# Scan states written over their drives in one ring, B rows read from PSUM, and steps*x made by GpSimd

### Which function is being tuned?

```python
xz = einsum('bsd,ed->bse', rmsnorm(h, norm_w), ip_w)
xi, z = split(xz, 2)
xi = silu(conv(xi, cw) + cb)
dt, Bm, Cm = split(einsum('bse,fe->bsf', xi, xp_w), [DR, DR + DS])
dt = softplus(einsum('bsr,er->bse', dt, dtp_w) + dtp_b)
dA = exp(dt[..., None] * A)
dBu = dt[..., None] * Bm[:, :, None, :] * xi[..., None]      # the "drives"
# step over t, for each of 16 states:
h = dA * h + dBu
y = sum over states of h * C
y = (y + xi * Dp) * silu(z)
h_stream = h_stream + einsum('bse,de->bsd', y, op_w)
```

### What does the change do?

Drives are written into a ring of 16 state tiles, and the scan writes its result over them in place. Column 0 of each tile is set by GpSimd, four states at a time: to the last column of the same tile, or to zero when a layer ends. ScalarE no longer copies first columns. After the decays of state `g`, ScalarE copies the B row of state `g + 2` into unused columns of the same PSUM buffer, and VectorE makes the drive of `g + 2` from there just before the scan of `g`. The decays and the copy share one semaphore step. GpSimd no longer waits for drives before its product with C, and makes steps*x from the third chunk on. The normalised stream gets two buffers, and the slots are new. `POOL_STATES` is empty, so GpSimd makes no drives.

```diff
-PAIRED = (0, 5, 6, 7, )
+DRIVE_LEAD = 2
+POOL_STATES = ()
-READS_AT = {2: [("cv", 1, 0), ("cv", 1, 1)], 3: [("xp", 1, 0)], 6: [("dt", 1, 0), ("dt", 1, 1)],
-            8: [("z", 1, 0)], 9: [("z", 1, 1)], 11: [("out", -1, 0), ("ms", 2, 0)],
-            14: [("xi", 2, 0)], 15: [("xi", 2, 1)]}
+READS_AT = {2: [('cv', 1, 0), ('cv', 1, 1)], 4: [('xp', 1, 0)], 5: [('dt', 1, 0), ('dt', 1, 1)],
+            8: [('out', -1, 0)], 9: [('ms', 2, 0), ('z', 1, 0)], 12: [('z', 1, 1), ('xi', 2, 1)], 15: [('xi', 2, 0)]}
-DTX_SLOT = 8
-NORM_SLOT = 13
+POOL_DTX_SLOT = 7
+NORM_SLOT = 10
...
-        U = sb("drives", [P, NUB, KI * SW])
-        H = sb("states", [P, NHB, KI * SW])
-        HP = sb("states_between_chunks", [P, DS, KI])
+        H = sb("drives_and_states", [P, DS, KI * SW])
+        def b_copy(g):
+            return DAR[:, g % NDA, KI * SW:KI * SW + TM]
...
 # ScalarE, decays(n, s)
-                    if s % 2 == 0:
-                        if c:
-                            act.wait_ge(s_kept, ((n // NCH * (NCH - 1) + c - 1) * DS + s) // KEEP + 1)
-                        firsts = U[:, g % NUB:g % NUB + 2, :].rearrange("p b (c t) -> p b c t", c=KI)[:, :, :, 0]
-                        act.activation(firsts, HP[:, s:s + 2, :] if c else HZ[:, :, :], ACT.Copy)
                     for k in range(KI):
                         ins = act.activation(scanned(DAR[:, g % NDA, :], n)[:, k, 1:1 + length], ...
+                    ahead = g + DRIVE_LEAD
+                    if b_in_psum(ahead):
+                        act.wait_ge(s_bc[ahead % NBB], 16 * (ahead // NBB + 1))
+                        ins = act.activation(b_copy(g), BC[:, ahead % NBB, 0, 0:length], ACT.Copy)
                     ins.then_inc(s_da, 1)
...
 # GpSimd
+                def steps_times_x(n):
+                    for i in range(KI2):
+                        work.when_taken(pool, ("cv", n, i))
+                        work.when_taken(pool, ("dt", n, i))
+                    pool.wait_ge(s_u, vector_drives((n - 1) * DS))
+                    pool.tensor_tensor(DTX[:, n % 2, :], DT[:, n % 2, :], XS[:, n % 2, :], ALU.mult).then_inc(s_dtx, 1)
...
                     pool.wait_ge(s_scan, g + 1)
-                    pool.wait_ge(s_u, drives_before_scan(g + 1))
...
+                    if g % KEEP == KEEP - 1 and n + 1 < NU:
+                        pool.wait_ge(s_hc, g + 1)
+                        held = scanned_states(g % DS - KEEP + 1, g % DS + 1)
+                        if n % NCH < NCH - 1:
+                            pool.tensor_copy(held[:, :, :, 0], held[:, :, :, TM]).then_inc(s_kept, 1)
+                        else:
+                            pool.memset(held[:, :, :, 0], 0.0).then_inc(s_kept, 1)
+                    if g % DS == POOL_DTX_SLOT and 2 <= n + 1 < NU:
+                        steps_times_x(n + 1)
...
 # VectorE
                 def drive(n, s):
-                    wait(dve, s_scan, g - NUB + 1)
-                    dve.wait_ge(s_bc[g % NBB], 16 * (g // NBB + 1))
+                    wait(dve, s_kept, (g - DS) // KEEP + 1)
+                    if b_in_psum(g):
+                        dve.wait_ge(s_da, g - DRIVE_LEAD + 1)
+                        b = b_copy(g - DRIVE_LEAD)
+                    else:
+                        dve.wait_ge(s_bc[g % NBB], 16 * (g // NBB + 1))
+                        b = BC[:, g % NBB, 0, 0:length]
...
                 def scan(n, s):
-                    wait(dve, s_hc, (g - NHB) // KEEP * KEEP + KEEP)
-                    dve.tensor_tensor_scan(H[:, g % NHB, 0:w], DAR[:, g % NDA, 0:w], U[:, g % NUB, 0:w], 0.0,
+                    dve.tensor_tensor_scan(H[:, s, 0:w], DAR[:, g % NDA, 0:w], H[:, s, 0:w], 0.0,
                                            ALU.mult, ALU.add).then_inc(s_scan, 1)
...
 # VectorE, the order: slot j of chunk n, g = n * DS + j
-                            for ahead in range(drives_before_scan(g - 1) if g else 1, drives_before_scan(g)):
-                                drive(ahead // DS, ahead % DS)
+                            ahead = g + DRIVE_LEAD
+                            if b_in_psum(ahead):
+                                drive(ahead // DS, ahead % DS)
                             if j == GATE_SLOT and n >= 1:
                                 gate(n - 1)
                             scan(n, j)
-                        if j == EARLY_DTX.get(n, DTX_SLOT) and 0 <= n + 1 < NU:
+                        if j == EARLY_DTX.get(n):
                             drive_rows(n + 1)
```

More of the change, by code:

```diff
@@ L139 @@
 LAG = 2
-PAIRED = (0, 5, 6, 7, )
 KEEP = 4
+DRIVE_LEAD = 2
+POOL_LEAD = 6
+POOL_STATES = ()
 KI2 = KI // 2
[L143 to L159, removed]
+ITEMS_AT = {0: [('cv', 1, 1), ('cv', 1, 0)], 1: [('xp', 1, 0)], 2: [('dt', 1, 0), ('dt', 1, 1)], 3: [('out', -1, 0)], 7: [('ms', 2, 0)], 8: [('z', 1, 0)], 9: [('z', 1, 1)], 10: [('xi', 2, 1)], 12: [('xi', 2, 0)]}
+READS_AT = {2: [('cv', 1, 0), ('cv', 1, 1)], 4: [('xp', 1, 0)], 5: [('dt', 1, 0), ('dt', 1, 1)], 8: [('out', -1, 0)], 9: [('ms', 2, 0), ('z', 1, 0)], 12: [('z', 1, 1), ('xi', 2, 1)], 15: [('xi', 2, 0)]}
 FINAL_AT = 11
 GATE_SLOT = 4
-DTX_SLOT = 8
-NORM_SLOT = 13
+POOL_DTX_SLOT = 7
+NORM_SLOT = 10
 AHEAD = 2
@@ L167 @@
 FIRST_WINDOW = -2
[L170 to L197, removed]
+EARLY_ITEMS_AT = {-1: {0: [('cv', 1, 0), ('cv', 1, 1)], 1: [('xp', 1, 0)], 2: [('dt', 1, 0), ('dt', 1, 1)]},
+ 0: {0: [('z', 0, 0), ('z', 0, 1)], 3: [('ms', 1, 0)], 4: [('xi', 1, 1), ('xi', 1, 0)], 6: [('cv', 1, 0), ('cv', 1, 1)], 8: [('xp', 1, 0)], 10: [('dt', 1, 1), ('dt', 1, 0), ('z', 1, 0), ('z', 1, 1)], 13: [('ms', 2, 0)], 15: [('xi', 2, 0), ('xi', 2, 1)]}}
+EARLY_READS_AT = {-1: {0: [('cv', 1, 0), ('cv', 1, 1)], 1: [('xp', 1, 0)], 2: [('dt', 1, 0), ('dt', 1, 1)]},
+ 0: {0: [('z', 0, 0)], 1: [('sq', 1, 0)], 2: [('z', 0, 1)], 3: [('ms', 1, 0)], 4: [('xi', 1, 1)], 5: [('xi', 1, 0)], 8: [('cv', 1, 0), ('cv', 1, 1)], 9: [('xp', 1, 0)], 11: [('dt', 1, 0), ('dt', 1, 1)], 12: [('z', 1, 0)], 13: [('sq', 2, 0)], 14: [('ms', 2, 0), ('z', 1, 1)], 15: [('xi', 2, 0), ('xi', 2, 1)]}}
 EARLY_NORMS = {-2: [(13, 0)], -1: [], 0: [(4, 1), (15, 2)]}
@@ L217, in mamba_uses, with by_pool, pool_drives, vector_drives @@
     return uses + LAST_ITEMS
[L220 to L229, removed]
+def by_pool(g):
+    return g >= POOL_LEAD and g % DS in POOL_STATES
+def pool_drives(g):
+    return sum(by_pool(i) for i in range(g))
+def vector_drives(g):
+    return g - pool_drives(g)
+def b_in_psum(g):
+    return DRIVE_LEAD <= g < NU * DS and not by_pool(g)
 def cut(cols, step=BANK):
@@ L249, in sem @@
             return ctx.enter_context(nc.semaphore(name))
-        NBB, NDA, NUB, NHB, NG, NZ, NW = 10, 2, 4, 8, 6, 3, 2
+        NBB, NDA, NG, NZ, NW = 10, 2, 6, 3, 2
         WA = sb("mamba_weights", [P, 2, A_COLS])
@@ L260, in mamba_stack @@
         XPAD = sb("conv_in", [P, KI, PAD + T])
-        HN = sb("mamba_normed", [P, KD, max(TM, QB)])
+        HNB = sb("mamba_normed", [P, 2, KD, max(TM, QB)])
+        HN = HNB[:, 0, :, :]
         RSTD = sb("mamba_rstd", [P, max(TM, QB)])
@@ L313, in mamba_stack @@
         s_u = sem("m_drives")
+        s_up = sem("m_drives_by_pool")
         s_da = sem("m_decays")
@@ L337, in scanned, with scanned_states @@
             return ap[:, 0:KI * (1 + TM)].rearrange("p (c t) -> p c t", c=KI)
+        def scanned_states(s0, s1):
+            return H[:, s0:s1, :].rearrange("p b (c t) -> p b c t", c=KI)
+        def b_copy(g):
+            return DAR[:, g % NDA, KI * SW:KI * SW + TM]
         def x_block(k, b):
@@ L499, in item @@
                         for k in range(KD):
-                            mm = pe.matmul(part(0), MEAN[:, :], HN[:, k, 0:length], start=(k == 0), stop=(k == KD - 1))
+                            mm = pe.matmul(part(0), MEAN[:, :], HNB[:, n % 2, k, 0:length], start=(k == 0), stop=(k == KD - 1))
                     if kind in ("xi", "z"):
@@ L509, in item @@
                             for k in range(KD):
-                                mm = pe.matmul(part(j), w[:, at + k * 2 * DI:at + k * 2 * DI + P], HN[:, k, 0:length],
+                                mm = pe.matmul(part(j), w[:, at + k * 2 * DI:at + k * 2 * DI + P], HNB[:, n % 2, k, 0:length],
                                                start=(k == 0), stop=(k == KD - 1))
@@ L602, in squares @@
                         work.when_taken(act, ("out", n - NCH, 0))
-                    if n:
-                        work.when_full(act, ("z", n - 1, KI2 - 1))
-                    act.activation(HN[:, :, 0:length], hT[:, :, start:start + length], ACT.Square).then_inc(s_sq, 1)
+                    if n >= 2:
+                        work.when_full(act, ("z", n - 2, KI2 - 1))
+                    act.activation(HNB[:, n % 2, :, 0:length], hT[:, :, start:start + length], ACT.Square).then_inc(s_sq, 1)
                 def final_squares(b):
@@ L686, in decays @@
                     wait(act, s_scan, g - NDA + 1)
-                    c = n % NCH
                     if g < NDA:
```

(52 more changed lines are left out.)

### Where does the old version spend its time?

The page is one execution under the profiler, slowest core; times in us unless marked ns, Lnnn a source line. Parts: engine busy times, 40 slices in busy tenths (PEclk is TensorE's granted clock), DMA queues, the critical chain, the costliest instruction groups (busy, mean ns, idle before and its releaser), DMA issues.

```text
span 1245.9 us, 16887 instructions; the slowest of 8 cores (1213.6 to 1245.9 us)
## 1 busy us (share of the span) xinstructions
PE 1125.6 (90%) x5592; PEld 798.3 (64%) x5592; DVE 839.1 (67%) x1071; ACT 716.6 (58%) x1772; POOL 521.5 (42%) x426
## 2 busy tenths in 40 slices
PE   8789989989989989968788889999999999999988
PEld 7566666666666666635456668455655888655676
DVE  1979999999999999997377761244453532356141
ACT  5678878877877877864376545354343233455121
POOL 0555565665565656564377430144432110054010
PEclk9899999999999999979799999888888999999898
DMA  6645554553555454330700031200003131300000
GB/s 190 118 76 110 115 76 71 118 129 68 96 67 133 69 73 68 70 75 3 218 1 2 25 112 47 89 1 1 1 1 102 34 102 34 101 1 1 1 1 9
DMA packets 45797, 81.31 MB, mean 65 GB/s; under 512 B 12560, under 2 KB 41232, under 8 KB 43536
## 3 DMA queue, kind: packets, MB, share of 16 engines
q1 hardware_dynamic: 45712, 80.24, 29.5%
HBM read 78.35 MB, written 1.90 MB: 64 GB/s over the span
## 4 chain that ended last, share of the span: by engine, by line
PE 42%; DVE 4%; ACT 3%; issue 3%; POOL 1%; DMA 0%; SPq 0%; DVEq 0%; ACTq 0%
PE PS L1358 6%; PE PS L1367 5%; PE PS L1445 5%; PE PS L1384 4%; PE PS L1313 4%; PE PS L1294 3%; PE PS L1288 3%; PE PS L1453 2%; PE PS L1302 2%; PE PS L1334 2%; ACT probs L1559 1%; PE PS L1321 1%; PE PS L1325 1%; PE PS L1431 1%; PE PS L1278 1%
## 5 line engine op out<-in xcount | busy, mean ns | idle before, releaser
L763 POOL TENSOR_TENSOR states_times_c<-states,b_c 128x768 f32<-128x768 f32 x192 | 321.1, 1682 | 207.6 <-DVE drives L813 174.8
L823 DVE TENSOR_TENSOR_SCAN states<-decays,drives 128x772 f32<-128x772 f32 x192 | 332.3, 1749 | 19.2 <-DVE drives L813 10.5
L561 PE MATMUL Y<-states_times_c,identity 128*128 128x512 f32 (+1 forms) x768 | 282.9, 508 | 12.2 <-POOL states_times_c L763 6.1
L698 ACT ACTIVATE decays<-steps,minus_a 128x192 f32<-128x192 f32 x768 | 276.6, 407 | 13.3 <-DVE states L823 10.6
L1233 POOL TENSOR_TENSOR probs<-probs,inverse_sums 128x512 f32<-128x512 f32 x160 | 162.5, 1045 | 219.9 <-DVE inverse_sums L1744 219.9
L561 PEld LDWEIGHTS Y<-states_times_c,identity 128*128 128x128 f32 x768 | 145.8, 197 | 126.0 <-issue 104.5
L813 DVE TENSOR_TENSOR drives<-steps_times_x,b_c 128x768 f32<-128x768 f32 x192 | 186.0, 988 | 3.5 <-DMA b_c<-bc_rows 3.5
L1559 ACT ACTIVATE probs<-PS,minus_max 128x512 f32<-128x512 f32 x160 | 108.7, 689 | 70.0 <-DVE minus_max L1738 70.0
L1738 DVE TENSOR_REDUCE minus_max<-PS 128x1 f32<-128x512 f32 x160 | 99.5, 683 | 48.5 <-PE PS L1358 48.5
L1367 PEld LDWEIGHTS PS<-identity,probs 128*128 128x128 f32 x640 | 75.4, 148 | 53.5 <-issue 37.1
L1367 PE MATMUL PS<-identity,probs 128*128 128x128 f32 x640 | 94.0, 294 | 9.1 <-ACT probs_turned L1566 9.1
(11 more groups left out here) (169 smaller groups left out, 1466.9 us busy)
## 6 DMA issues: line engine op xcount, KB each, us to landing
b_c<-bc_rows SPq DMA_DIRECT2D x192, 192.0 KB, 4.7
self_weights<-self_w SPq DMA_DIRECT2D x2, 3072.0 KB, 17.4
cross_weights<-cross_w SPq DMA_DIRECT2D x2, 3072.0 KB, 12.5
ff_weights<-ff_w SPq DMA_DIRECT2D x2, 3072.0 KB, 12.5
mamba_weights<-mamba_a SPq DMA_DIRECT2D x3, 1423.0 KB, 11.3
out_weights<-out_w SPq DMA_DIRECT2D x4, 1024.0 KB, 6.4
conv_diagonals<-diagonals SPq DMA_DIRECT2D x3, 1024.0 KB, 10.1
mamba_out_weights<-mamba_b SPq DMA_DIRECT2D x4, 512.0 KB, 9.8
```

The costliest lines, as they stand in the source:

```text
L561: mm = pe.matmul(Y[:, x:y], IDENT[:, :], G[:, g % NG, x:y], start=(s == 0), stop=(s == DS - 1), skip_group_check=True)
L698: ins = act.activation(scanned(DAR[:, g % NDA, :], n)[:, k, 1:1 + length], DT[:, n % 2, k * length:(k + 1) * length], ACT.Exp, scale=NEGA[ ...
L763: pool.tensor_tensor(blocks(G[:, g % NG, :], n), scanned(H[:, g % NHB, :], n)[:, :, 1:1 + length], BC[:, g % NBB, 1, 0:length].unsqueeze(1 ...
L823: dve.tensor_tensor_scan(H[:, g % NHB, 0:w], DAR[:, g % NDA, 0:w], U[:, g % NUB, 0:w], 0.0, ALU.mult, ALU.add).then_inc(s_scan, 1)
```

### How long did it take before?

| what | value |
|---|---|
| median of 3 runs | 1233.23 us (1232.33 to 1233.41) |
| profiled execution, slowest of 8 cores | 1245.9 us |
| VectorE busy, 200 to 300 us | 97.83 us |
| ScalarE busy, 200 to 300 us | 79.93 us |
| TensorE busy, 200 to 300 us | 91.26 us |
| GpSimd busy, 200 to 300 us | 59.67 us |
| decays, ScalarE, 768 operations | 276.6 us busy |
| softplus (steps), ScalarE, 48 operations | 16.3 us busy |
| copies of first columns, ScalarE, 96 operations | 20.2 us busy, 210 ns each |

### What did the forecast say?

VectorE was taken to bound the selective-scan stage, about the first 565 us. 1233 - 20 (VectorE work saved) + 31 (idle behind ScalarE) = 1244, less a few us for copies: 1240 us, range 1214 to 1258; slower 0.58.

### What happened to the run time?

The kernel now needs 3.0% more time.

The kernel after the change took 1266.65 us (1263.75 to 1268.82, 4 runs) against 1232.78 us before: the ratio is 1.0302, with a 95% interval of 1.0265 to 1.0338. It is slower by 34 us.

What follows compares the result with a forecast made beforehand.

Steps and rivals of the forecast that it cites:

- drive with B from PSUM, 16 times: VectorE's drive reads one operand from PSUM: 0.95 us instead of 0.99, 16 x 0.04 = 0.7 us a chunk saved.
- steps*x moved to GpSimd: The steps*x product, 1.13 us a chunk, leaves VectorE for GpSimd, which has over 40% of the stage free.
- VectorE idle before drives and scans: ScalarE's long insertions hit VectorE: idle 2.3 us (convolution) and 2.1 us (steps); 4.4 us a chunk, was 1.6; some 31 us.
- copies of first columns gone, shorter copies: Shorter copies and the removed first-column copies (0.2 us per pair) take a few us back, 1244 to 1240 us.
- the stretch put at 8.4 us: ScalarE's convolution insertion, 4.8 us, with a group on each side: 8.4 us against 6.1 us of VectorE work.
- GpSimd bounds nothing: The product states*C on GpSimd no longer waits for drives; this was given no effect on the time.

### Why the prediction had the sign and missed the size

The prediction was 1240 us, in a range of 1214 to 1258 us, 7 us slower than before. The kernel became 34 us slower, at 1266.65 us. Step by step, in us per chunk (there are 12 chunks; the gate products of six successive chunks of core 0, between 139 and 414 us, stood 45.70 us apart before; after the change it was 48.64 us, so +2.9):

| step | forecast | measured |
|---|---|---|
| drive with B from PSUM, 16 times | -0.7 | -0.6 (15.5 to 14.9 us busy) |
| steps*x moved to GpSimd | -1.1 | -1.1 |
| VectorE idle before drives and scans | +2.8 (1.6 to 4.4) | +3.5 (1.4 to 4.9) |
| norm beside GpSimd | not seen | +1.4 (0.84 to 2.27 us busy) |
| copies of first columns gone, shorter copies | -0.4 | not seen |
| in sum | +0.6 | +3.2, against +2.9 by the gates |

**The main cause was named, and is shown.** The drive now waits for the group that ScalarE makes two states back. ScalarE may start that group only when a scan has freed its PSUM buffer. Where it first has an insertion of about 4.8 us (convolution) or 3.9 us (steps), with table loads at both ends, VectorE stands still: 2.38 and 2.53 us a chunk. With the B copies and this wait taken out, and the ring, the slots, the free GpSimd and its steps*x all kept, the ratio to the kernel before fell from 1.0302 to 1.0069, about 29 us, and a chunk of core 0 from 48.64 to 46.33 us. With the wait alone put back, and no copies, the ratio rose to 1.0327 and the chunk to 49.19 us. So the earlier wait is enough for the loss. The copies lengthen the idle time: on core 0 between 100 and 560 us it was 24.9 us without both, 40.6 us with the wait alone and 49.1 us in the change. But with its B row in PSUM a held-back drive takes 0.95 us, and with B in SBUF it took 2.56 us beside GpSimd's steps*x, so the copies give that time back. The size was low: I counted 2.3 and 2.1 us where 2.38 and 2.53 came (and the stretch put at 8.4 us, the insertion of 4.8 us with a group of 1.75 us on each side, adds up to 8.3).

**The step that failed was "GpSimd bounds nothing".** The prediction took GpSimd's wait for drives away and put that at no cost. The kernel before let GpSimd start only after VectorE's next drives, and the norm (two VectorE operations that normalise the stream for a later chunk) stood in front of those drives; so the old wait kept the norm clear, too, but for the tail of the product before. Freed of it, GpSimd starts its product at the end of the scan, by the trace 0.04 us after the norm begins in one chunk of the slowest core, and the two norm operations take 2.25 us instead of 0.93. With GpSimd made to wait for the norm and nothing else changed, the norm's operations went from 1.04 to 0.42 us each, 15.0 us in all, a chunk of core 0 from 48.64 to 47.45 us, and the kernel from 1266.65 to 1256.39 us (ratio 1.0302 to 1.0234). Of the 2.6 us a chunk that the forecast missed, the norm is 1.4 us, the idle time 0.7 us and the deduction below 0.4 us. An engine with 40% of its time free still mattered, by when it starts. The Trainium skill, "SBUF — State Buffer", section "Who interferes with whom", says that a VectorE instruction with two SBUF inputs contends with a GpSimd instruction that reads SBUF, and that the order of issue decides who blocks. The traces of the drives agree: with the drive reading SBUF and starting 0.15 us ahead, it kept 0.93 us and GpSimd's product took 2.31 instead of 1.68 us; where GpSimd was 0.06 us ahead, the drive took 2.56 us. For the norm the recorded starts are too close to show the order: VectorE's first norm operation starts 0.04 us ahead of GpSimd's product, and yet it is the one that takes 1.93 us, the second 0.40 us.

**The cheaper drive had the forecast size, but its reason was not told apart.** The prediction laid 0.04 us a drive on the PSUM operand. The drive went from 0.99 to 0.93 us, but in steady stretches it took 0.93 us with B in SBUF as well, once GpSimd was free to start with the end of the scan. With B in SBUF and GpSimd held back as before, most drives took 1.03 us, for they began 0.2 us before the end of a GpSimd product. So the new order of the two engines saves it without PSUM; that the sum came out was luck in part.

**The last deduction was not there.** I took 4 us off for removed copies of first columns and shorter copies. A B copy measured 0.312 us as a mean, against the estimate of 0.31, and the 0.2 us copies had stood where ScalarE waited for scans in any case, with 43.1 and 20.3 us of idle time before them in the kernel before:

```profile
L696 ACT ACTIVATE drives<-states_between_chunks 128x8 f32<-128x8 f32 x64 | 13.5, 211 | 43.1 <-DVE states L823 43.1
...
L696 ACT ACTIVATE drives<-zero_states 128x8 f32<-128x8 f32 x32 | 6.7, 210 | 20.3 <-DVE states L823 20.3
```

No run took this term by itself; that it was worth nothing is read from these rows.

**The start was not counted apart.** On core 0 the first gate product comes 6.2 us later (93.02 to 99.24 us), and the last 35.0 us later (584.7 to 619.7 us). On the slowest core two waits of 4.8 and 5.8 us for ScalarE stand in the first 95 us. The first chunks have slots in a table of their own. The last gate also shows that the scan stage of the kernel before lasts until about 585 us, not 565.

**The new slots were no part of the loss.** With the old ones, and all else of the change kept, the kernel took 1280.6 us. What the change did gain was real and is kept without the wait: a state takes 2.52 us instead of 2.63 us between the insertions. But the same 2.52 us came with B read from SBUF, because there VectorE is ahead of GpSimd; the PSUM copy bought speed that starting first gives as well. What it still buys is that a held-back drive is safe from GpSimd.

Left open: the last 0.7% between the kernel before and the change without B copies and wait was not divided up; the long norm, at 2.1 us a chunk there too, and the start (first gate at 99.5 us) both lie in it. From chunk to chunk that kernel takes 46.33 us against 45.70. These 0.6 us are less than the 1.3 us by which the norm is longer (2.14 against 0.84 us busy), so the rest of the change does gain there. A B copy with a semaphore of its own, ahead of the decays, wasn't tried: ScalarE would then write decays into the PSUM bank whose B row VectorE is reading. The Trainium skill, "PSUM — Partial Sum Buffer", section "PSUM bank collisions raise a hardware error", says that two engines on one bank and quadrant at once raise an error; no run here shows it.

### What carries over to other kernels?

Before an operand is handed through a double-buffered engine, count from which event that engine may start and at which instruction its result is now needed: moving the need one instruction earlier cost about 32 us of 1240 here (ratio 1.0069 to 1.0327), though ScalarE had been busy for only 80 of each 100 us. Over half of that was idle time; most of the rest came because the held-back drive now met a GpSimd instruction. When a wait between VectorE and GpSimd is removed, list everything that the wait kept apart, not only the pair it was written for; then see which of the two starts first, since the later one pays where their starts lie clearly apart, as with 0.15 us here. Look at the busy time of instructions that the change did not mean to touch: here the norm took more than twice as long (0.84 to 2.27 us a chunk).

### What did the runs show of the hardware that was not expected?

A drive and a GpSimd product that both read two SBUF operands can start 0.15 us apart in each of the steady states without any cost to VectorE (0.93 us, and 2.31 us for GpSimd). The same two engines with the order turned cost VectorE up to 1.6 us (2.56 instead of 0.95 us). At 0.04 us apart by the trace the recorded order did not tell who would wait: the norm operation that started first took 1.93 instead of 0.42 us, and GpSimd's product kept its 1.68 us. An operand in PSUM made no difference to the drive's own time in steady stretches: 0.92 to 0.93 us either way. The scan, with its decays in PSUM, stayed at 1.75 us beside GpSimd in every run.
